# Plain transposes, centers summed by VectorE, zeros between the heads, and a restart whose parts overlap

## The diff under test

- The turn back of x (L918 before) multiplied by a matrix that held an identity and, in 16 more columns, the averaging; now it is a plain transpose. VectorE sums the 49 tokens of each center from the copied `xn`, and the factor 1/49 moves into `summed` and the norm's floor.
- The projection gave both heads of a pair for each center and VectorE chose; now `uT` has 16 columns of zeros beside each head's 16, and two accumulating products give the chosen head directly. `factors`, `first_heads` and `second_heads` become `shares`.
- Entering the second pass: the hidden maximum over the free axis is taken right behind the last `hmax`, the column-to-row turn comes earlier, and the first hidden products go to banks 3 to 5. Leaving it: the chain of the second scale moves from the end of the second pass into the next first pass, ahead of the first `t` tokens.

```diff
-                    n = (hi - lo) // TN
-                    src = bank(part, C + 1, n * BN).rearrange("c (t n) -> c t n", n=BN)[:, :, 0:TN]
-                    nc.scalar.copy(xn[:, k % 2, lo:hi].rearrange("c (t n) -> c t n", t=n), src)\
+                    nc.scalar.copy(xn[:, k % 2, lo:hi], bank(part, C + 1, hi - lo))\
...
-                    h = 3 * (k % 2)
+                    h = 3 - 3 * (k % 2)
...
+            def second_scale(g):
+                largest_of_row(2 * g, 1)
+                group_scale(2 * g, 1)
+
+            def stats(s, b0, g=0):
+                def step(k, q, place, use):
+                    if s == "t" and place == 0 and g > 0:
+                        second_scale(g)
...
-                sums = pair(0, C + 1, T * BN).rearrange("c (t n) -> c n t", n=BN)[:, TN:BN, :]
-                v.reduce_sum(cenx[:, k % 4, :], sums, AX.X).then_inc(S["cen_x"], 1)
+                blocks = xn[:, k % 2, :].rearrange("c (a r b w) -> c a b r w", a=4, r=PW, b=4)
+                v.tensor_reduce(cenx[:, k % 4, :].rearrange("c (a b) -> c a b", a=4), blocks, AX.XY, ALU.add)\
+                    .then_inc(S["cen_x"], 1)
...
-                v.tensor_tensor(heads(uT[:, :]), heads(bank(4, C + 1, HM)),
-                                cenx[:, k % 4, :].unsqueeze(1).broadcast_to([C + 1, HEADS, CENTERS]), ALU.add)\
+                sums = cenx[:, k % 4, :].unsqueeze(1).broadcast_to([C + 1, HEADS, CENTERS])
+                v.scalar_tensor_tensor(uT[:, :, 0, :], sums, 1.0 / AREA, heads(bank(4, C + 1, HM)), ALU.mult, ALU.add)\
...
-                v.tensor_scalar(hmul[:, :], const("head_of_center"), rden[:, :], None, ALU.mult).then_inc(S["a_mul"], 1)
-                v.tensor_scalar(a1[:, :], bank(5, HM, C), hmul[:, 0:1], None, ALU.mult).then_inc(S["a_half"], 1)
-                v.scalar_tensor_tensor(aggp[:, :], bank(5, HM, C, C), hmul[:, 1:2], a1[:, :], ALU.mult, ALU.add)\
-                    .then_inc(S["a_done"], 1)
+                v.tensor_scalar(aggp[:, :], bank(5, HM, C), rden[:, :], None, ALU.mult).then_inc(S["a_done"], 1)
...
+                    if u1 == 2 * FC and place == GQ - 1:
+                        reached(dve, h_max, (q + 1) * (2 * FC))
+                        largest(hmax[:, :], 0, 128)
...
-                largest_of_row(2 * g + 2, 1)
-                group_scale(2 * g + 2, 1)
...
-                        ins = mm(bank(part, C + 1, BN, (t - t0) * BN), xnT[:, k % 4, t, :], backm[:, t, :], start=True, stop=True)
+                        ins = tr(bank(part, C + 1, TN, (t - t0) * TN), xnT[:, k % 4, t, :], ident[0:TN, 0:TN])
...
-                for c in range(4):
-                    n = 2 * CENTERS
-                    ins = mm(ps[c * n:(c + 1) * n, 5, 0:VN], uT[:, c * n:(c + 1) * n], V[:, c, :], start=True, stop=True)
+                n, turned = 2 * CENTERS, uT[:, :, :, :].rearrange("c h s m -> c (h s m)")
+                for h in range(2):
+                    for c in range(4):
+                        ins = mm(ps[c * n:(c + 1) * n, 5, 0:C + 1], turned[:, (2 * c + h) * n - h * CENTERS:(2 * c + h + 1) * n - h * CENTERS],
+                                 V[:, c, h, :], start=h == 0, stop=h == 1)
...
+            def second_largest(g):
+                reached(pe, b_y, g * (2 * GQ))
+                column_to_row(2 * g, 1)
+                row_to_column(2 * g, 1)
...
-                        ins = hidden(bank(3 * (k % 2) + c, 128, HT), place, k % 2, c)
+                        ins = hidden(bank(3 - 3 * (k % 2) + c, 128, HT), place, k % 2, c)
                     ins.then_inc(bh_ps, 1)
                     if place == 0 and k == 0:
                         row_to_column(2 * g + 1, 0)
+                        done(pe, "q_done", g * GQ + (GQ - 1 + X))
...
-                done(pe, "q_done", g * GQ + (GQ - 1 + X))
+                reached(pe, h_max, g * (GQ * 2 * FC) + GQ * 2 * FC)
+                column_to_row(2 * g + 1, 0)
                 done(pe, "cos_done", g * GQ + (GQ - 1 + M))
                 done(pe, "t_done", g * GQ + (GQ - 1 + A))
-                reached(pe, h_max, g * (GQ * 2 * FC) + GQ * 2 * FC)
-                column_to_row(2 * g + 1, 0)
                 second_pass(pe, g, [(0, up), (3, down)])
-                reached(pe, b_y, g * (2 * GQ) + 2 * GQ)
-                column_to_row(2 * g + 2, 1)
-                row_to_column(2 * g + 2, 1)
+                reached(pe, b_high, g * (2 * GQ) + 2 * GQ)
```

## The program it belongs to

```python
x = x + _L0_conv_ref(_ln_c(x), ...)
t = _to_tokens(x)
t = t + _L0_ffn_ref(_ln_t(t), ...)

def _L0_conv_ref(x, ...):
    ...
    centers = _adaptive_avg_pool(f, PROP, PROP)      # 4 x 4 centers, 49 tokens each
    sim = sigmoid(sim_beta + sim_alpha * einsum('bmc,bnc->bmn', cen_n, tok_n))
    idx = argmax(sim, axis=1)
    sim = sim * one_hot(idx)
    agg = (einsum('bmn,bnc->bmc', sim, v2) + vc) / (sim.sum(-1, keepdims=True) + 1.0)
    out = einsum('bmn,bmc->bnc', sim, agg)
    ...
    out = einsum('bdhw,od->bohw', out, Wp) + bp

def _quantize_activations_groupwise(x):             # 5 groups of 6 images, gamma of each
    gamma = jnp.max(jnp.abs(ag))
    xq = clip(ag * QB / (gamma + EPS), -QB + EPS, QB - EPS)
def _L0_ffn_ref(x, W1, b1, W2, b2):
    h = gelu(_bitlinear(x, W1, b1))
    return _bitlinear(h, W2, b2)
```

## Where the time went without the edit

| what | before |
| --- | --- |
| measured time, median of 3 | 3075.8 us |
| the profiled execution: its time / its span | 3076.73 / 3074.8 us |
| PE / PEld busy | 2920.0 (95%) / 2045.4 (67%) us |
| DVE / ACT / POOL busy | 2711.2 (88%) / 2183.9 (71%) / 1775.7 (58%) us |
| mean granted TensorE clock | 0.972 |
| 740 to 1090 us: PE, DVE, ACT, POOL busy of 350 | 346.6, 325.2, 246.7, 241.0 us |
| same `n` reduction (L694) in two turns of the first pass | starts at 999.23 and 1017.90 us |
| start of the four L987 / the four L1022 transposes behind them | 1017.69 / 1018.07 us |
| start of the eight L937 products (97 wide) / the L954 behind them | 1009.26 / 1009.57 us |
| mean of `hmul` (L732) / of the second half of the share (L741) | 244 / 309 ns, 128 each |

### Its profile

The page is one execution under the profiler, slowest core; times in us unless marked ns, Lnnn a source line. Parts: engine busy times, 40 slices in busy tenths (PEclk is TensorE's granted clock), DMA queues, the critical chain, the costliest instruction groups (busy, mean ns, idle before and its releaser), DMA issues.

```text
span 3074.8 us, 62578 instructions
## 1 busy us (share of the span) xinstructions
PE 2920.0 (95%) x20790; PEld 2045.4 (67%) x20790; DVE 2711.2 (88%) x5906; ACT 2183.9 (71%) x4510; POOL 1775.7 (58%) x4154
## 2 busy tenths in 40 slices
PE   3999999999999999999999999999999999999984
PEld 2677777557777765677776567777765777776553
DVE  3788888889999989899999989999989999998976
ACT  1677777887777779677676977777789777777942
POOL 1566666336666653666666346666643666665342
PEclk9999999999999999999999999999999999999986
DMA  1011111002222210222221012222100222221034
GB/s 50 19 38 33 33 33 33 9 17 64 64 64 64 69 43 1 53 73 66 71 70 52 1 45 68 64 64 64 56 25 17 64 64 64 64 64 48 1 87 134
DMA packets 30933, 154.75 MB, mean 50 GB/s; under 512 B 6483, under 2 KB 6676, under 8 KB 30612
## 3 DMA queue, kind: packets, MB, share of 16 engines
q1 hardware_dynamic: 30612, 150.74, 17.7%
HBM read 76.06 MB, written 74.66 MB: 49 GB/s over the span
## 4 chain that ended last, share of the span: by engine, by line
POOL 41%; PE 33%; issue 19%; ACT 3%; DVE 3%; POOLq 0%; SPq 0%; DMA 0%; DVEq 0%
PE ps L1029 9%; PE ps L1078 8%; POOL eq L447 5%; PE ps L954 5%; POOL mo_x L389 5%; POOL mo_t L389 5%; POOL mo_x L381 3%; PE ps L918 2%; POOL cinv L441 2%; POOL mo_t L376 2%; PE ps L962 2%; PE ps L994 1%; POOL n2c L404 1%; PE ps L1012 1%; POOL csq L399 1%
## 5 line engine op out<-in xcount | busy, mean ns | idle before, releaser
L954 PE MATMUL ps<-wfT,xn 97*112 97x384 f32 x1792 | 727.7, 514 | 1.0 <-ACT sq L518 0.6
L1029 PE MATMUL ps<-tok,w1T 98*128 98x392 f16 x2880 | 614.5, 337 | 1.6 <-ACT turns L577 1.6
L518 ACT ACTIVATE sq<-ps 112x384 f32<-112x384 f32 x896 | 432.5, 490 | 224.6 <-PE ps L954 222.0
L770 DVE TENSOR_REDUCE hmax<-ps 128x1 f32<-128x392 f32 x720 | 393.6, 561 | 63.4 <-PE ps L1029 51.4
L1029 PEld LDWEIGHTS ps<-tok,w1T 98*128 98x128 f16 x2880 | 284.9, 99 | 204.1 <-issue 48.4
L954 PEld LDWEIGHTS ps<-wfT,xn 97*112 97x112 f32 x1792 | 282.4, 181 | 179.8 <-issue 53.2
L694 DVE TENSOR_REDUCE n<-sq 112x32 f32<-112x1536 f32 (+1 forms) x256 | 394.3, 1540 | 8.4 <-ACT sq L518 5.3
L574 ACT ACTIVATE turns<-ps,scale 128x1176 f32<-128x1176 f32 x240 | 367.6, 1532 | 41.5 <-DVE scale L790 36.6
L461 POOL CAST turns<-turns 128x392 f16<-128x392 f32 x240 | 169.3, 706 | 355.7 <-ACT turns L574 347.6
L485 ACT ACTIVATE xnT<-ps,mo_x 112x96 f32<-112x96 f32 x896 | 305.2, 455 | 63.7 <-POOL mo_x L391 63.6
L845 DVE SCALAR_TENSOR_TENSOR turns<-turns 128x1176 f16<-128x1176 f32 x240 | 333.5, 1390 | 0.0
(11 more groups left out here) (140 smaller groups left out, 6227.2 us busy)
## 6 DMA issues: line engine op xcount, KB each, us to landing
xbuf<-in_x SPq DMA_DIRECT2D x64, 588.0 KB, 4.8
out<-xbuf SPq DMA_DIRECT2D x64, 588.0 KB, 6.0
turns<-out SPq DMA_DIRECT2D x60, 588.0 KB, 6.4
out<-turns SPq DMA_DIRECT2D x60, 588.0 KB, 4.4
cst<-in_constants SPq DMA_DIRECT2D x1, 644.0 KB
tok<-in_L_ffn_W SPq DMA_DIRECT2D x2, 142.5 KB
wf<-in_L_conv_Wf SPq DMA_DIRECT2D x1, 144.0 KB
tok<-in_L_conv_Wv SPq DMA_DIRECT2D x1, 144.0 KB
```

The costliest lines, as they stand in the source:

```text
L518: nc.scalar.activation(sq[:, t, :], bank(2 + t % 2, TN, D), ACT.Square).then_inc(f_sq, 1)
L770: v.tensor_reduce(o, bank(6 + u % 2, 128, HT), AX.X, ALU.max, apply_absolute_value=True)\
L954: mm(bank(2 + t % 2, TN, D), xn[:, k % 2, t * TN:(t + 1) * TN], wfT[:, :], start=True, stop=True)\
L1029: ins = mm(dst, w1T[:, c * 128:(c + 1) * 128], tok[:, bass.ds(place, 1), part, s * HT:(s + 1) * HT].rearrange("p a n -> p (a n)"), start=p ...
```

## Expected

The prediction took a ring of waits through VectorE, GpSimd, ScalarE and TensorE to bound the kernel, though TensorE looks full. It summed 3075.8 + 29 (longer turns) - 20 (restarts) = 3085 us, between 3040 and 3112.

## On the chip

About level: a run takes 0.19% less time than it did.

The changed kernel took 3071.5 us (median of 20 runs, 3062.3 to 3078.0), the kernel before 3075.8 us beside it. The ratio is 0.9981, with a 95% interval of 0.9973 to 0.9990: a little faster, by less than 0.2%. The profiled execution took 3074.2 us with a span of 3072.4 us, 2.4 us less than before.

A forecast was written before the change was run, and what follows sets the result against it.

The forecast's parts named there:

- each turn of the first pass grows by 0.24 us: First pass: `cosb` at 7.18 instead of 6.94, no gap in VectorE's run to `top`; 29 us over 120 turns.
- sixteen narrow products: Projection on TensorE: about 0.6 us, eight in 0.31, so it ends about 0.2 us later.
- The wait of the fifth `hmax`: First-pass turn: fifth `hmax` at 5.83, third at 4.54; it waits for TensorE, whose bank the third releases.
- the way to the other side: Narrow products overlap, VectorE's waits vanish, the sum fits in; each turn loses 0.2 us, 3032 us; faster 0.37.
- the sum grows to an estimated 0.96 us: VectorE's sum for the centers, just ahead of `cosb`: from 0.27 us to an estimated 0.96.
- VectorE saves 0.55 elsewhere: First-pass turn: `hmul` and the second half of the share go from VectorE, 0.24 and 0.31 us.
- TensorE's wait shrinks: First-pass turn: the 0.43 us wait before VectorE's third `hmax` shrinks.
- the ring of waits that sets the turn: First pass: VectorE up to `top`, GpSimd's `eq`, moments, ScalarE's `xnT`, TensorE's turn back, VectorE again; turn 18.67 us.
- the restarts gain about 4 us each: Entering both passes: earlier steps free about 1.8 and 0.9 us, half-clock time perhaps 1 to 2; five times, 20 us.
- The first Gelu of the second pass: Entering the second pass: it waits 7.76 us for the scale and would start about 0.9 us earlier.
- the forecast of slower: Whole kernel: 3085 us expected against 3075.8 before, with a chance of 0.47 for slower.

## Afterwards

### Why the prediction was wrong

The forecast was a slower kernel, 3085 us with a chance of 0.47 for slower; it came out faster, 3071.5 us, inside the range.

Two terms first. A change of passes is the stretch from the last `sim` (VectorE's masked step) of one first pass to the first `sim` of the next, with the second pass between them; there are five. The restart is the part of the change that moves steps there.

The main cause of the outcome: in the profiles the change gained 12.3 us in the changes of passes, mostly with a higher granted clock (75.1 us at 1.2 GHz in them, 95.6 before), and gave back 10 elsewhere. It gave back 7 us because the centers' sum, now 0.96 us of VectorE instead of 0.27, takes 0.69 us more of each turn, and the plain transposes let VectorE reach it only 0.65 us earlier. It gave back 3 us in the last stretch, where TensorE ran at a clock of 0.82 instead of 0.85. With the restart alone the kernel took 3060.2 us, a ratio of 0.9940 to the kernel before; with all three parts it is 0.9981. With the sum cut to 7 of its 49 tokens, and all else as in the changed kernel, it took 2992 us.

- Forecast: each turn of the first pass grows by 0.24 us, 29 us in all. This is the step that failed. The direction held, the size was four times too large: the turn grew by 0.06 us, from 18.67 to 18.73, so about 7 us in all. VectorE reached the sum almost 0.2 us sooner than I had laid out, and two terms of the layout made that.
  - The projection. I took sixteen narrow products, each 97 wide into 32 partitions, as twice the time of eight others that hold the next work for 0.31 us, and let VectorE's denominators start 0.2 us later. The sixteen held the next work for 0.47 us, just as the eight of 194 before, and the denominators came 1.29 us after `uT` in both kernels. Against this stands that the first four transposes held the next work for 0.46 us and not for 0.38.
  - The wait of the fifth `hmax` (VectorE's maximum of the hidden layer, six to a turn). I put it 1.29 us behind the third; it came after 1.16 (the three took 1.73 us together, the last of them 0.57; before it was 1.32), because TensorE had only three transposes left to do there instead of six passes, and was free when the third `hmax` released the bank.

  The prediction had named the overlap of the narrow products as the way to the other side, but drew too much from it: the turn did not fall by 0.2.
- The Trainium skill, page "TensorE: Matmul & The Clock Gate", section "Part 3: Packing small matmuls", says that products placed in different 32x32 tiles of the array run at the same time. The trace agrees: of the sixteen products, which go to the four quarters of the output partitions in turn, four start within 0.02 us and the next four 0.1 us later. The eight wide ones did the same, at 0.19 us from four to four. So the time stayed because twice the products are each half as wide, not because the overlap is new.
- Forecast: the sum grows to an estimated 0.96 us, VectorE saves 0.55 elsewhere, TensorE's wait shrinks. The sum was right: 960 ns. That the ring of waits that sets the turn goes through VectorE here was right too: cutting the sum by 0.70 us cut the turn by 0.63. That the zeros save 0.55 us did not matter. With transposes and the sum but without the zeros the turn was 18.73 us as well. With the zeros but without the transposes it was 18.69 us, and VectorE waited 0.72 us for TensorE instead.
- Forecast: the restarts gain about 4 us each, 20 in all. The profile of the change has 12.3 us, that of the restart alone 20.3, in an execution 7 us below its median. So the size was fair for the restart alone and too large for the change, and the reason was mostly not right. I gave 2.7 of the 4 us to steps that start earlier and 1 to 2 to the clock. The first Gelu of the second pass, which I had 0.9 us earlier, started 0.43 us earlier (17.85 instead of 18.28 us behind the last `sim`). With the old order kept and small products, which nobody reads, put where TensorE idles, the changes of passes fell by 18.0 us and the kernel took 3055.7 us against 3070.5 beside it. In the kernel before, one of five, at a clock of 0.97, took 130.4 us against 135.2 to 137.6 for those at 0.91 and 0.92. What the order gives at full clock is little: with small products added to both orders, 16.28 instead of 16.60 us from the last long Gelu to the first `sim`. With nearly as many of them in the changed kernel it was the slower one, 3065.3 us against 3055.7; that is how far the forecast of slower held.
- Not foreseen: the last stretch. This is the end of the run, turns without the feed-forward part. TensorE is not full there (82 of 105 us busy), and with plain transposes each turn has less work for it; the clock fell from 0.85 to 0.82 and the stretch took 2.9 us more. In all traces its length goes with the clock. The four kernels without plain transposes took 100.5 to 102.5 us at 0.85 to 0.88: the kernel before with and without added products, the restart alone, and zeros with restart. The four with them took 105.4 to 108.6 us at 0.77 to 0.82. The longer sum is not the reason, as with 7 of 49 tokens it was 107.1 us at 0.79. Chance has a part: the same steps took 105.4 us in one kernel and 108.0 in another, and 102.5 and 100.5 without the transposes. That TensorE's smaller work causes the lower clock fits all of these runs, but no run added work there, so it is not shown.
- The page "TensorE: Matmul & The Clock Gate", section "What's actually happening", of the Trainium skill says that the low clock is the default and that activity releases it. The traces of the kernel before, without and with the added small products, agree: the five changes of passes held 95.6 us at 1.2 GHz without them and 51.2 us with them, and took 677.1 and 659.1 us.

Put together: with the turn at its measured 0.06 us, 7 us instead of 29, and 20 us off at the restarts the same sum gives 3063 us; the restarts' 12.3 and the last stretch's 2.9 in the profile make it 3073, close to the measured 3071.5. The forecast of slower came from one term, the growth of the turn.

What stays open: how the 12.3 and 20.3 us of the restart split between chance and order. The clock's state at a change of passes differs between executions of one kernel (the kernel before ran from 3057.5 to 3084.4 us), and there is one trace of each kernel. That the new order raises the clock is more than chance: the restart alone had a mean clock of 0.976 to 0.978 in its five executions, the 16 of the kernel before beside it 0.970 to 0.978, and only one of them above 0.975.

### What to carry to other kernels

Work moved from TensorE to VectorE pays only if the ring of waits that closes each turn does not run through the place where it lands; lay out that ring from one `uT` to the next and put the new step on it before counting busy time. Where TensorE has many short pauses between phases, read the granted clock of the phase that follows: filling the pauses with products that nobody reads gave 0.37% here, twice what the change gave. Narrow products that go to different quarters of the output partitions can be doubled in number without time, if each is half as wide.

### What the runs showed of the hardware

- The way back into the first pass fell to half clock although TensorE was never idle for long: in the 8 us ahead of it (1227 to 1235 us of the kernel before) it was busy for 4.05 us, with a longest pause of 1.6 us, at a clock of 0.99, and the next 10 us ran at 0.50 while it was busy all the time.

```profile
1235.00:1245.00 10.00, 10.00 (x29) 5.68 (x30) 4.99 (x13) 3.19 (x6) 4.97 (x9) 0.50 0.36 93
...
1227.00:1235.00 8.00, 4.05 (x20) 2.25 (x21) 6.30 (x11) 5.43 (x9) 0.71 (x1) 0.99 0.16 34
```

- One kernel's time follows the clock that it happens to be granted: of 23 runs of the kernel before, those with a mean clock of 0.979 took 3057.5 us, those with 0.972 took 3076.5 us. A change of 0.2% can be told from that only by many runs.
- VectorE's sum over 784 elements in blocks of 7, read with strides from SBUF, took 960 ns. The plain reductions of 896, 1152 and 1536 elements took 1074, 1342 and 1739 ns, about 1.04 ns for each further element, which would make 958 ns for 784: the strides cost nothing that shows.
